# Second one-hots of twelve table lookups moved from VectorE to ScalarE, and a coefficient block moved behind the last lookup

### What is the reference?

```python
e = jnp.stack([tbl_0[ids[:, 0]], ..., tbl_15[ids[:, 15]]], axis=1)      # (2048, 16, 16)
A = jnp.repeat(r_x0, 16, axis=1)                                        # (2048, 624, 16)
Bm = jnp.repeat(e, 39, axis=2).reshape(b, 624, 16)
z = jnp.einsum('bnh,bnd,nk,khd,kd->bkh', A, Bm, alpha, w, hv[..., 0])
h = jnp.concatenate([z.reshape(b, -1), dense_ctx], axis=1)
h = jnp.maximum(h @ W_top1 + b_top1, 0.0)
h = jnp.maximum(h @ W_top2 + b_top2, 0.0)
y = h @ W_top3
```

### What was edited?

Twelve of the 36 one-hots, always the second of a table (c = 1), are made by ScalarE: those of tables 2, 4, 5 and 7 in the first half, and 1 to 8 in the second. Each takes two activations, `Abs` of the distance between digit and partition, then `Relu` of 1 minus it, in place; the second waits for the first. In the first half they stand behind the spreading of the sums and ahead of the rounding of the dense inputs, in the second behind the copies, the z copies and a first ReLU of groups 1 and 2. TensorE's lookups, and SyncE's second load of the digits, count both engines' one-hots. The coefficient blocks stand behind lookups 4 (four calls), 6 (four) and 8 (eight), instead of 2, 4, 6 and 8 with four each.

```diff
-LAST_COEF_AT = (2, 4, 6, 8)
+LAST_COEF_AT = {4: 4, 6: 4, 8: 8}
+HOTS_BEHIND_RELU = {2: (5,)}
+HOTS_BEHIND_SPREAD = {1: (1, 2), 2: (6, 7)}
+HOTS_BEHIND_Z = {1: (3, 4), 2: (8,)}
...
+ACT_HOTS = ((2, 4, 5, 7), tuple(range(1, NSMALL)))
...
+def vector_hots(half, n):
+
+    return sum(2 - (m in ACT_HOTS[h]) for h in range(half + 1) for m in range(NSMALL if h < half else n + 1))
...
+def scalar_hots(half, n):
+
+    return sum(m in ACT_HOTS[h] for h in range(half + 1) for m in range(NSMALL if h < half else n + 1))
...
-                    sp.wait_ge(onehot_ready, 2 * NSMALL)
+                    sp.wait_ge(onehot_ready, vector_hots(0, NSMALL - 1))
+                    if ACT_HOTS[0]:
+                        sp.wait_ge(act_onehot, scalar_hots(0, NSMALL - 1))
...
+            def scalar_onehot(half, n):
+
+                act.wait_ge(low_in[n // 3], 16 * (half + 1))
+                if half > 0:
+                    act.wait_ge(onehot_used, NSMALL + n + 1)
+                act.activation(onehot[:, n, 1, :], low_h[0:RC, n, :], ACT.Abs, scale=-1.0,
+                               bias=low_sb[:, 1:2]).then_inc(distance_done, 1)
+                act.wait_ge(distance_done, scalar_hots(half, n))
+                act.activation(onehot[:, n, 1, :], onehot[:, n, 1, :], ACT.Relu, scale=-1.0,
+                               bias=one_sb).then_inc(act_onehot, 1)
...
+            for n in ACT_HOTS[0]:
+                scalar_onehot(0, n)
             round_dense()
...
                         if g > 0 and c == LAYER1_AT[i]:
                             relu1(g - 1, i)
+                            if i == 0:
+                                for n in HOTS_BEHIND_RELU.get(g, ()):
+                                    scalar_onehot(1, n)
                 if g < GROUPS - 1:
                     spread_group(g + 1, 1 - p)
+                for n in HOTS_BEHIND_SPREAD.get(g, ()):
+                    scalar_onehot(1, n)
                 if g > 0:
                     relu2(g - 1)
                     copy_y(g - 1)
                 copy_z(g, p)
+                for n in HOTS_BEHIND_Z.get(g, ()):
+                    scalar_onehot(1, n)
...
-                for c in range(2):
+                for c in range(1 if n in ACT_HOTS[u // 2] else 2):
                     dve.tensor_scalar(onehot[:, n, c, :], low_h[0:RC, n, :], low_sb[:, c:c + 1], None,
                                       ALU.is_equal).then_inc(onehot_ready, 1)
...
-                pe.wait_ge(onehot_ready, 2 * (u // 2 * NSMALL + n + 1))
+                pe.wait_ge(onehot_ready, vector_hots(u // 2, n))
+                if scalar_hots(u // 2, n) > 0:
+                    pe.wait_ge(act_onehot, scalar_hots(u // 2, n))
...
-                    for k in range(made, made + K // len(LAST_COEF_AT)):
+                    for k in range(made, made + LAST_COEF_AT[n]):
                         last_coef(k)
-                    made += K // len(LAST_COEF_AT)
+                    made += LAST_COEF_AT[n]
```

More of the change, by code:

```diff
@@ L132, in shape_constants @@
     high_digit = np.broadcast_to(np.arange(DMAX), (P, DMAX))
-    return slot_mask, np.concatenate([slot_block, half, low_digit, high_digit], 1).astype(np.float32)
+    one = np.ones((P, 1))
+    return slot_mask, np.concatenate([slot_block, half, low_digit, high_digit, one], 1).astype(np.float32)
 def dlrm_tower(nc, ids, ids_d, small_tables, tables, x0_m, x0_l, dense_t, alpha, w_hv, w1z, w1d, w2, b2, w3,
@@ L164, in dlrm_tower @@
         w3_sb = sb("w3_sb", [P, N2 // P])
-        masks_sb = sb("masks_sb", [P, J + 6 + DMAX])
+        masks_sb = sb("masks_sb", [P, J + 7 + DMAX])
         block_sb, half_sb = masks_sb[:, 0:J], masks_sb[:, J:J + 4]
         low_sb, high_sb = masks_sb[0:RC, J + 4:J + 6], masks_sb[:, J + 6:J + 6 + DMAX]
+        one_sb = masks_sb[0:RC, J + 6 + DMAX:J + 7 + DMAX]
         parts = sb("parts", [RC, PARTS, W], BF16)
@@ L247, in dlrm_tower @@
         onehot_ready = sem("onehot_ready")
+        distance_done = sem("distance_done")
+        act_onehot = sem("act_onehot")
         onehot_used = sem("onehot_used")
```

### What did one profiled run look like?

One profiled execution on the slowest core, in us unless ns is written; L12 is line 12 of the kernel. 1 busy time (PEld: TensorE's weight loads), 2 busy tenths in 40 slices (PEclk: granted clock), 3 DMA queues, 4 the chain that ended last, 5 costly groups with the idle time before them and its releaser, 6 DMA issues.

```text
span 193.6 us, 5077 instructions
## 1 busy us (share of the span) xinstructions
PE 164.8 (85%) x2170; PEld 123.2 (64%) x2170; DVE 148.5 (77%) x171; ACT 65.8 (34%) x211; POOL 110.4 (57%) x119
## 2 busy tenths in 40 slices
PE   0456996368969998998979999999999899899992
PEld 0445996336757676676757777867667566575681
DVE  3697699788999989999898779687993993795000
ACT  3693051902411353134111811271136227311322
POOL 4788777777777877777777777777773000000000
PEclk9999999657999999999999999999999999999999
DMA  5689999993299969501990099109918920000000
GB/s 117 203 294 349 261 222 224 232 246 84 70 330 251 237 167 204 153 10 11 222 219 13 9 206 224 31 7 214 231 14 172 218 54 0 3 0 0 3 0 2
DMA packets 16402, 26.63 MB, mean 138 GB/s; under 512 B 4060, under 2 KB 6620, under 8 KB 16252
## 3 DMA queue, kind: packets, MB, share of 16 engines
q1 hardware_dynamic: 12460, 25.22, 53.3%
q0 software_dynamic: 3632, 1.06, 4.5%
q10 hardware_dynamic: 288, 0.04, 0.1%
HBM read 26.26 MB, written 0.05 MB: 136 GB/s over the span
## 4 chain that ended last, share of the span: by engine, by line
PE 60%; DVE 25%; issue 7%; DMA 3%; ACT 3%; SPq 1%; DVEq 0%; ACTq 0%
PE bank L679 16%; PE bank L700 14%; DVE prod L586 14%; PE bank L710 11%; PE bank L635 11%; DVE onehot L531 4%; PE bank L669 3%; DVE picked L543 3%; PE bank L694 3%; DMA prod<-small_tables 3%; ACT spread L409 2%; DVE prod L503 1%; DVE parts L507 1%; PE bank L618 1%; DVE e_all L547 1%
## 5 line engine op out<-in xcount | busy, mean ns | idle before, releaser
L338 POOL DMA_INDIRECT e_all<-tbl,ids_sb x112 | 109.0, 973 | 35.3 <-issue 33.8
L586 DVE TENSOR_TENSOR prod<-x_main,bank 128x2048 f32<-128x2048 f32 x32 | 72.2, 2279 | 8.7 <-issue 7.5
L679 PE MATMUL bank<-prod,coef 128*32 128x256 f32 x640 | 44.1, 394 | 8.6 <-DVE prod L586 8.5
L635 PE MATMUL bank<-parts,onehot 125*128 125x80 bf16 (+1 forms) x864 | 38.7, 209 | 4.1 <-DVE onehot L531 4.0
L635 PEld LDWEIGHTS bank<-parts,onehot 125*128 125x128 bf16 x864 | 36.6, 106 | 8.0 <-issue 3.4
L409 ACT ACTIVATE spread<-e_all 128x128 f32<-128x128 f32 (+3 forms) x128 | 28.9, 328 | 14.6 <-DMA e_all<-tbl,ids_sb 8.8
L679 PEld LDWEIGHTS bank<-prod,coef 128*32 128x32 f32 x640 | 17.1, 111 | 22.8 <-DVE prod L586 9.0
L710 PE MATMUL bank<-h_sb,w_sb 128*128 128x256 f32 x128 | 31.5, 390 | 0.0
L700 PE MATMUL bank<-z_sb,w1z_sb 128*128 128x256 f32 x128 | 30.3, 379 | 0.0
L710 PEld LDWEIGHTS bank<-h_sb,w_sb 128*128 128x128 f32 x128 | 23.2, 189 | 8.3 <-issue 4.1
L419 ACT ACTIVATE h_sb<-bank 128x512 f32<-128x512 f32 x16 | 9.6, 597 | 52.7 <-PE bank L700 52.7
(11 more groups left out here) (41 smaller groups left out, 59.8 us busy)
## 6 DMA issues: line engine op xcount, KB each, us to landing
x_main<-x_m SPq DMA_DIRECT2D x16, 512.0 KB
x_last<-x_l SPq DMA_DIRECT2D x32, 256.0 KB
low_h<-low_dram SPq DMA_DIRECT2D x6, 768.0 KB, 8.4
e_all<-tbl,ids_sb POOLq DMA_INDIRECT x112
x_last<-dense_t SPq DMA_DIRECT2D x1, 1024.0 KB, 10.6
prod<-small_tables SPq DMA_DIRECT2D x1, 672.0 KB, 5.4
w1z_sb<-w1z SPq DMA_DIRECT2D x1, 512.0 KB, 18.5
w_sb<-w SPq DMA_DIRECT2D x1, 512.0 KB, 16.8
```

The lines of the kernel that those rows point to most:

```text
L338: pool.indirect_dma_start(out=e_all[:, t * E + s * D:t * E + (s + 1) * D], out_offset=None, in_=tables[s], in_offset=bass.IndirectOffsetOn ...
L586: dve.tensor_tensor(prod[:, c, :, :], x0[:, p, :, :], value_bank(g, c // 2)[:, c % 2 * GB:(c % 2 + 1) * GB].unsqueeze(1).broadcast_to([P, ...
L635: last = pe.matmul(look_ps[i % 2][:, t * w:(t + 1) * w], onehot[:, n, c, at:at + P], parts[:, part, col:col + w], start=(t == 0 and c == 0 ...
L679: last = pe.matmul(z_ps[p][32 * q:32 * q + 32, a * GB:(a + 1) * GB], coef[:, c, 4 * a + q, :], prod[:, c, 4 * a + q, :], start=(c == 0 and ...
```

### How long did it take before?

| what | us |
|---|---|
| runs of the kernel | 196.53, 197.52, 198.72 (median 197.52) |
| the profiled execution, its own time | 195.42 |
| its span | 193.6 |
| TensorE busy | 164.8 (85% of the span) |
| VectorE busy | 148.5 (77%) |
| GpSimd busy | 110.4 (57%) |
| ScalarE busy | 65.8 (34%) |

### Did it help?

New time over old: 0.9903, so faster.

The changed kernel takes 194.29 us (median of 20 runs, 193.80 to 196.25), the kernel before 196.31 us in 20 runs beside them (194.53 to 198.72). The ratio is 0.9903, with an interval of 0.9881 to 0.9924. That is 1.9 us less, where 2.9 were forecast. That the predicted 194.6 is met to 0.3 us is in part luck: before came out 1.2 us lower than its first three runs, and 2.9 us off 196.31 would be 193.4.

What follows compares the result with a forecast made beforehand. TensorE was taken as full from 100 to 140 us, with VectorE one-hots on the path only before 33 us and three times between 74 and 97. Gains 1.6 + 1.3 = 2.9 us off the 197.52 median give 194.6; range 192.7 to 197.1.

Steps and rivals of the forecast that it cites:

- A pair on ScalarE 2.3 us: Two dependent 125x1024 activations making one one-hot on ScalarE, priced at 1.13 us each from a plain copy plus bias.
- one VectorE one-hot less 0.45: Each one-hot removed from VectorE's path was priced at 0.45 us, half the chain's first pair of 0.90.
- The slow-activation rival: Activations on 16-bit rows are slow, up to 5.4 us a pair, making table 7 late; 205 us, chance 0.07.
- The second half, 1.3 us: One one-hot fewer ahead of each of three contractions between 77 and 99 us, 3 x 0.45 us; bounds 0.9 to 1.7.
- The term of 0 us for this: Two ScalarE pairs in group 1 make the second ReLU 0.45 us late, absorbed by later idle time; no cost.
- The first half, 1.6 us: In the first nine lookups, lookup 3 begins 1.95 us earlier, of which 1.6 stays; bounds 1.2 to 2.0.
- a limit of 32.3: The forecast is wrong if ScalarE's first-group copies start later than 32.3 us.
- three signs of being wrong: TensorE waiting over 1 us for ScalarE one-hots, first-group copies after 32.3 us, or a release by group 2's gathers.
- The eight matmuls behind lookup 8, 0 us: Coefficient matmuls moved behind lookup 8 take 1.04 us of TensorE's 4.03 us idle time before the first transposes; no cost.
- The cover: TensorE's idle time before the first transposes hides the moved coefficient matmuls; if it failed, the price would be 1.04 us.
- The clock did not stay up: Rival: shorter idle time near 35.8 us keeps TensorE's clock from falling, 0.7 us more gained; 193.9 us, chance 0.28.
- the gathers would eat the first gain: Rival: group 2's gathers land near 66.6 us, so only the second half's 1.3 us remains; 196.2 us, chance 0.25.

Runs made afterwards that it cites:

- e4: Changed kernel with ScalarE's one-hots of second-half tables 1 and 2 moved behind group 0's z copies, ahead of group 2's gathers; 194.26 us, ratio 0.9887 to before.
- e3: Kernel before with only the second half's one-hots (tables 1 to 8) on ScalarE, coefficient blocks as before; ratio 0.9952 to before.
- e2: Changed kernel with only the first half's one-hots (tables 2, 4, 5, 7) on ScalarE, new coefficient blocks kept; ratio 0.9963 to before.
- e1: Changed kernel with all one-hots on VectorE, so only the new coefficient block places remain; ratio 0.9989 to before.
- e9: Kernel before with 18 idle TensorE matmuls, six ahead of lookup 0 and twelve behind the coefficients; 196.38 us, ratio 0.9918 to before.
- e11: e4 with 18 idle TensorE matmuls, six ahead of lookup 0 and twelve behind the coefficients; 195.44 us, ratio 0.9906 to before.
- e6: e4 without the gathers of one of the seven big tables, whose part is set to zero; 194.07 us, ratio 0.9896 to before.
- e5: e4 with the main loads (x0 and MLP weights) held back until five lookups are done; 194.53 us, ratio 0.9886 to before.
- e12: e5 with six idle matmuls ahead of lookup 0 and none behind the lookups; median 194.88 us, ratio 0.9894 to before.
- e7: e4 with both later main loads and one big table's gathers left out; 193.11 us, ratio 0.9764 to before, six scattered runs.
- e8: Kernel before with the main loads held back until five lookups are done; 196.96 us, ratio 1.0031 to before.

### Why was the prediction right, and where it was wrong?

Faster, by nearly 1%: right, with the smaller of the gains that were summed.

**The prices were right.** A pair on ScalarE 2.3 us (measured 2.3), one VectorE one-hot less 0.45 (0.43 in e4, where nothing else stands in the way). The slow-activation rival is out.

**The second half, 1.3 us: the mechanism right, the size a little high.** The waits ahead of the three contractions fell from 1.24, 0.52 and 1.08 to 0.37, none and 0.80. That is 1.67 us off, and 0.17 and 0.41 of waiting for ScalarE came on, net 1.09. By elapsed time the first contraction gains 0.10 us on the one near 58.7, the second 0.60 more and the third 0.39 more, where the forecast had 0.45 at each. e3 alone measures 0.9, and its interval reaches 1.6, so the runs do not exclude 1.3. The prediction's point that ScalarE is tight in group 1 was right, for a reason it had given to a rival: the gathers of group 2 landed at 67.26, not at 64.6, and the one-hot and the ReLU came late behind them (75.21 instead of 73.3). The term of 0 us for this was too small: in the profiles it cost 0.33 us ahead of the first contraction, as e4 shows.

**The first half, 1.6 us: this is the step that failed.** The forecast had lookup 3 start at 20.25 and lookup 7 at 28.25, and said of lookup 8 that it "waits for VectorE" and "starts near 29.7". Lookup 3 started at 20.79, and lookup 7 at 26.81. The forecast had left open whether the fast pace comes as early in the sequence as before or at the same microsecond; it did neither reliably: it came at 20.1 us here, at 24.8 in e2 with the same first half, at 25.5 in before. Lookup 8 started at 30.88, since TensorE had no instructions. The working knew only engines and semaphores as holds. The copies of group 0 therefore started at 33.82, not at the 31.8 of the forecast (1.35 us ahead of before's 33.15, where it wrote 1.25) and past a limit of 32.3 that the prediction had set for itself. A second of its three signs of being wrong came too, the release by the gathers of group 2 (67.26); the third did not, TensorE waited 0.17 us for a ScalarE one-hot, not over 1. e2 gives 0.7 us for this half; the profiled pair gives nothing. Why 0.7 of it survives in the runs is not settled. The moment at which the slow pace ends differs, as said; with the wall behind it a late start is forgiven, and an execution of before that is slow in this stretch would pay in full. That fits with the runs of the changed kernel lying closer together (17 of 20 within 0.9 us, before's 20 over 4.2), and with those of e1 and e2, which meet the wall too (0.8 and 0.9 us over twelve, against 1.5 in e3, which does not). But no run tests it, and e9, with a stall and runs over 4.1 us, does not fit.

**The eight matmuls behind lookup 8, 0 us: right in effect, wrong in size.** They ran at half clock, 3.57 us for sixteen records instead of 2, and left 1.53 us of idle time ahead of the transposes instead of 3.0. In e2, where the clock stayed up, they took 1.93 us and left 3.14. The cover held in both.

**The rivals.** The clock did not stay up; it fell earlier, in the stall, and the fills of e9 to e11 could not hold it either. That the gathers would eat the first gain described a wait that did appear, on ScalarE, but in the changed kernel it is not what took the gain: e6 has fewer gathers and the same time. Where the first half had a gain left, the gathers did eat of it: TensorE waited 0.63 us in e2, 0.84 in e5 and 0.95 in e12 for the copies of group 2, which started when the gathers had landed.

One rule bears on the failed step. The Trainium skill (Runtime: NRT & Kernel Launch, Instruction fetch mechanics) says that each engine fetches its instructions ahead in 16 KB blocks by a queue of its own and that the crossing is mostly hidden. The traces agree on the block and the queue. They disagree on the cost: beside loads that fill the DMA engines TensorE stood 1.66 to 3.23 us in the eight kernels of the table, and 0.51 or less at that place where those loads came later (e5, e7, e12).

### What carries over to other kernels?

Before an early stretch is made faster, see when the instruction blocks land in it: a wait with the releaser "issue" on an engine whose inputs are there, in the middle of a row of like matmuls, next to full DMA queues, was a fetch in all these traces. Look for the instruction packet beside it, for not every "issue" is one: ahead of lookup 6 the changed kernel has 0.42 us of it at 25 us, while its blocks landed at 17.7 and 29.55. The stall moves with the number of instructions, not with the work. A gain from a wait that is removed must be followed to the next hold of every kind, and one profiled execution can show a gain (e12) that most runs do not.

### What was not expected of the hardware?

- TensorE went on 1.26 to 1.48 us after its instruction block had landed, in all eight cases of the table, and the block landed between 28.6 and 29.9 us in them, where the bulk loads ran beside it, at 23.2 to 24.1 when they came later (e5, e7, e8, e12). The packet itself took about as long either way, 1.22 us in the changed kernel, 0.96 in e5 and 1.44 in e12; what moved was its start.
- A granted clock of 1.00 in a stretch need not be a reading. Here are the five microseconds from 20 us in before and then in e8. TensorE is full in both and does 63 and 64 matmuls, but one is shown at a clock of 1.00 and the other at 0.50. Lookups 3 and 4 take 3.36 us in both, against 1.88 for as many matmuls in e2 once it is fast. The trace of before holds no record of the clock ahead of 25.5 us, and the view gives 1.00 where it has none.

```profile
20.00:25.00 5.00, 5.00 (x63) 5.00 (x61) 3.27 (x9) 0.26 (x1) 3.87 (x4) 1.00 1.06 238
```

```profile
20.00:25.00 5.00, 5.00 (x64) 5.00 (x62) 3.32 (x9) 1.97 (x3) 3.92 (x4) 0.50 0.29 86
```

- The last gather of a group lands 6.65 us after its issue in before at 47 us, and 9.9 in the changed kernel at 67 (issued at 57.38).
- e9, before with eighteen idle matmuls and a stall, is faster than before by 0.8% in its ratio and by 0.3% in the medians. This was not looked into.
